# A gated cross-attention block on one core: the first tile's projections in plain float32, other load order and layouts, and some work put on other engines

## The diff under test

- The first tile's keys, values and queries are made by plain float32 matmuls (two per projection in place of six) straight from the staged weights; the splits of those weights come later (steps -4 to 3), for the second tile on. The output weights' low part is made on VectorE instead of GpSimd.
- The order of the weight chunks, the ring (6 in place of 4) and the point from which a buffer is free are other ones. The second tile's x is loaded by itself. Small vectors come in one load, the norm weights in one, and all weights lie in DRAM as they lie in a partition.
- The context comes transposed from DRAM, so TensorE no longer turns it; its high part is an ACT copy from SBUF of its own, its low part a DVE subtraction of its own.
- Gate and up weights are rounded in steps 2 to 5, straight into their place by VectorE, and their largest absolute value is reduced; a flag made of it (0 or NaN) is added to the feed-forward's input. Down weights are rounded in steps 6 and 7 as before.
- For the last tile the down projection takes `fuse` unsplit in float32, and VectorE adds the result to x. Output is stored by one DMA a tile in place of two.
- For the first tile the key sum and product move from GpSimd to VectorE.

```diff
-CHUNKS = [("kv", 0), ("kv", 1), ("kv", 2), ("q", 0), ("kv", 3), ("q", 1), ("q", 2), ("o", 0), ("q", 3),
-          ("gate", 0), ("o", 1), ("gate", 1), ("o", 2), ("o", 3), ("up", 0), ("up", 1), ("down", 0), ("down", 1)]
+CHUNKS = [("kv", 0), ("kv", 1), ("q", 0), ("kv", 2), ("kv", 3), ("q", 1), ("q", 2), ("q", 3),
+          ("o", 0), ("o", 1), ("o", 2), ("o", 3),
+          ("gate", 0), ("gate", 1), ("up", 0), ("up", 1), ("down", 0), ("down", 1)]
 FF_CHUNKS = [c for c in CHUNKS if c[0] in ("gate", "up", "down")]
...
-SPLIT_AT = {-4: [("kv", 0), ("kv", 1), ("kv", 2)], -3: [("q", 0)], -2: [("kv", 3)], -1: [("q", 1)],
-            0: [("q", 2), ("o", 0)], 1: [("q", 3), ("o", 1)], 2: [("o", 2)], 3: [("o", 3)]}
+WIDE = 4
+
+
+SPLIT_AT = {-4: [("kv", 0)], -3: [("kv", 1)], -1: [("kv", 2), ("kv", 3)],
+            0: [("q", 0), ("q", 1)], 1: [("q", 2), ("o", 0)], 2: [("q", 3), ("o", 1)], 3: [("o", 2), ("o", 3)]}
 SPLIT_ORDER = [c for at in sorted(SPLIT_AT) for c in SPLIT_AT[at] if c[0] != "o"]
-ROUND_AT = {0: 0, 2: 1, 3: 2, 4: 3, 5: 4, 6: 5}
+ROUND_AT = {2: 0, 3: 1, 4: 2, 5: 3, 6: 4, 7: 5}
...
 SHORT_OF_VECTOR = (3,)
 
-TABLES_AHEAD_OF = ("kv", 2)
-RING = 4
+RING = 6
...
-                    elif kind_before in ("kv", "q"):
+                    else:
                         sp.wait_ge(w_lo_ready, SPLIT_ORDER.index(CHUNKS[before]) + 1)
-                    else:
-                        sp.wait_ge(quant_done, FF_CHUNKS.index(CHUNKS[before]) + 1)
+                    if kind_before == "kv":
+                        sp.wait_ge(kv_made[KV_KINDS[i_before]], 1)
+                    elif kind_before == "q":
+                        sp.wait_ge(q_made, i_before + 1)
...
-
-            for r in range(2):
-                sp.dma_start(x_sb[r * LEN:(r + 1) * LEN, 0, :], x_by_half[1 - r][:, 0, :]).then_inc(x0_in, 16)
-            sp.dma_start(ctx_sb[:, 0, :], ctx_rows[:, 0, :]).then_inc(ctx_in_sem[0], 16)
-            sp.dma_start(const[:, :], constants).then_inc(const_in, 16)
+                    sp.dma_start(staged(n, FF), ff_parts[kind][i]).then_inc(chunk_in[n], 16)
+
+            def load_context(u, m):
+
+                if isinstance(u, int) and tile(u, m) == 0:
+                    sp.wait_ge(kv_made["v_ctx"], 1)
+                else:
+                    sp.wait_ge(xt_lo_ready, tile(u, m))
+                sp.dma_start(ctx_t[:, m, :, :].rearrange("p c n -> p (c n)").unsqueeze(1),
+                             ctx_cols[:, bass.ds(tile(u, m + 2), 1), :]).then_inc(ctx_in_sem[m], 16)
+
+            def store_tile(u, m):
+                sp.wait_ge(result_ready, tile(u, m) + 1)
+                sp.dma_start(out_rows[:, bass.ds(tile(u, m), 1), :], x1[:, m % 2, :].unsqueeze(1))\
+                    .then_inc(x1_free[m % 2], 16)
+
+            sp.dma_start(x_sb[:, 0, :], x_rows[:, 0, :]).then_inc(x0_in, 16)
+            sp.dma_start(const[:, C_ID:C_ID + P], constants[:, C_ID:C_ID + P]).then_inc(ident_in, 16)
+            sp.dma_start(ctx_t[:, 0, :, :].rearrange("p c n -> p (c n)"), ctx_cols[:, 0, :])\
+              .then_inc(ctx_in_sem[0], 16)
             load_chunk(0)
             load_chunk(1)
-            for n, w in enumerate((q_norm_w, k_norm_w)):
-                row = w.rearrange("(a d) -> a d", a=1)
-                sp.dma_start(rope[:, 2 * n, :], row.broadcast_to([P, DIM])).then_inc(small_in, 16)
-                for f in range(2):
-                    sp.dma_start(rope[:, 2 * n + 1, f * HALF:(f + 1) * HALF],
-                                 row[:, (1 - f) * HALF:(2 - f) * HALF].broadcast_to([P, HALF])).then_inc(small_in, 16)
-            sp.dma_start(k_w_col[:, :], k_norm_w.rearrange("(d a) -> d a", a=1)).then_inc(small_in, 16)
-            for n in range(2, RING):
+            sp.dma_start(rope[:, :, :].rearrange("p a n -> p (a n)"),
+                         norm_rows.rearrange("(a n) -> a n", a=1).broadcast_to([P, 4 * DIM])).then_inc(rows_in, 16)
+            sp.dma_start(const[:, 0:C_ID], constants[:, 0:C_ID]).then_inc(const_in, 16)
+            sp.dma_start(small[:, :], columns).then_inc(small_in, 16)
+            for n in range(2, 5):
                 load_chunk(n)
-            for n, w in enumerate((g_xattn, g_ffn)):
-                sp.dma_start(gates[:, n:n + 1], w.rearrange("(a n) -> a n", a=1).broadcast_to([P, 1]))\
-                  .then_inc(late_in, 16)
-            for n, w in enumerate((gate_scale, up_scale)):
-                sp.dma_start(ff_rows[n * FC:(n + 1) * FC, :], w.rearrange("(c p) -> c p", p=P)).then_inc(late_in, 16)
+            sp.dma_start(x_sb[:, 1, :], x_rows[:, 1, :]).then_inc(x1_in, 16)
+            sp.dma_start(ctx_t[:, 1, :, :].rearrange("p c n -> p (c n)"), ctx_cols[:, 1, :])\
+              .then_inc(ctx_in_sem[1], 16)
+            for n in range(5, RING + 2):
+                load_chunk(n)
             sp.dma_start(down_rows[:, :], down_scale.rearrange("(a n) -> a n", a=1).broadcast_to([P, HID]))\
-              .then_inc(late_in, 16)
-            sp.dma_start(ctx_sb[:, 1, :], ctx_rows[:, 1, :]).then_inc(ctx_in_sem[1], 16)
-            for n in range(RING, RING + 2):
-                load_chunk(n)
-            def load_context(u, m):
-
-                sp.wait_ge(xc_turned, tile(u, m) + 1)
-                sp.dma_start(ctx_sb[:, m, :].unsqueeze(1), ctx_rows[:, bass.ds(tile(u, m + 2), 1), :])\
-                  .then_inc(ctx_in_sem[m], 16)
-
-            def store_tile(u, m):
-                sp.wait_ge(result_ready, tile(u, m) + 1)
-                for r in range(2):
-                    sp.dma_start(out_by_half[1 - r][:, bass.ds(tile(u, m), 1), :],
-                                 x1[r * LEN:(r + 1) * LEN, m % 2, :].unsqueeze(1)).then_inc(x1_free[m % 2], 16)
-
+              .then_inc(down_rows_in, 16)
+            sp.dma_start(x_sb[:, 2:TILES, :], x_rows[:, 2:TILES, :]).then_inc(x_in, 16)
             load_context(0, 0)
-            for r in range(2):
-                sp.dma_start(x_sb[r * LEN:(r + 1) * LEN, 1:TILES, :], x_by_half[1 - r][:, 1:TILES, :])\
-                  .then_inc(x_in, 16)
             for n in range(RING + 2, len(CHUNKS)):
-                if n == CHUNKS.index(("o", 1)):
+                if n == CHUNKS.index(("gate", 1)):
                     load_context(0, 1)
                 load_chunk(n)
             with sp.Fori(1, TILES // 2 - 1) as u:
...
+            def native(dst, lhs, weights):
+
+                for i in range(KC):
+                    last = nc.tensor.matmul(dst, lhs(i), weights[:, i * GW:(i + 1) * GW], start=(i == 0),
+                                            stop=(i == KC - 1))
                 return last
...
                     for c in range(FC):
-                        if last_tile(u, ff_m) and c % 2 == 0:
-                            pe.wait_ge(fuse_hi_ready, tile(u, ff_m) * 3 + c // 2 + 1)
-                            pe.wait_ge(fuse_lo_ready, tile(u, ff_m) * 3 + c // 2 + 1)
+                        if last_tile(u, ff_m):
+                            if c % 2 == 0:
+                                pe.wait_ge(fuse_ready, tile(u, ff_m) * 3 + c // 2 + 1)
+                            last = nc.tensor.matmul(ff_bank(u, ff_m, piece)[:, 0:HID],
+                                                    fuse_part(u, ff_m, c // 2)[:, c % 2, :],
+                                                    w_down[:, c, :].bitcast(f32), start=(c == 0), stop=(c == FC - 1))
+                            continue
                         for a, part in enumerate((fuse_hi, fuse_lo)):
                             last = nc.tensor.matmul(ff_bank(u, ff_m, piece)[:, 0:HID], part[:, c, :], w_down[:, c, :],
                                                     start=(c == 0 and a == 0), stop=(c == FC - 1 and a == 1))
...
-                    pe.wait_ge(xt_lo_ready, t1 + 1)
-                    if isinstance(u, int) and t1 == 0:
+                    if first_tile(u, m + 1):
+                        n = CHUNKS.index(("kv", j))
+                        pe.wait_ge(chunk_in[n], 16)
+                        if kind.endswith("ctx"):
+                            pe.wait_ge(ctx_in_sem[0], 16)
+                            native(kv_bank(u, m + 1, j)[:, :], lambda i: ctx_t[:, 0, i, :], staged(n, CHUNK_COLS))\
+                                .then_inc(kv_made[kind], 1)
+                        else:
+                            pe.wait_ge(xt_hi_ready, 1)
+                            native(kv_bank(u, m + 1, j)[:, :], lambda i: xt_first[:, i, :], staged(n, CHUNK_COLS))\
+                                .then_inc(kv_made[kind], 1)
+                        return
+                    pe.wait_ge(xt_lo_ready, t1)
+                    if isinstance(u, int) and t1 == 1:
                         split = SPLIT_ORDER.index(("kv", j)) + 1
                         pe.wait_ge(w_hi_ready, split)
                         pe.wait_ge(w_lo_ready, split)
...
-                    if isinstance(u, int) and 0 <= step(u, k + 1) < GROUPS:
-                        split = SPLIT_ORDER.index(("q", step(u, k + 1))) + 1
```

(184 more changed lines are left out.)

112 lines of the change are left out of this document (51 added, 61 removed).

## The program it belongs to

```python
# attention: 16 query heads, 4 key/value heads of 128
h = layernorm(x)
q, k, v = h @ wq, h @ wk, h @ wv          # wq (256, 2048), wk and wv (256, 512)
kc, vc = ctx @ wk_ctx, ctx @ wv_ctx       # (256, 512) each
q, k, kc = rms_norm(q) * q_norm_w, rms_norm(k) * k_norm_w, rms_norm(kc) * k_norm_w
q, k = rope(q), rope(k)
scores = q @ concat(kc, k).T / sqrt(128) + causal mask on the own part
y = softmax(scores) @ concat(vc, v) @ wo  # wo (2048, 256)
x = x + tanh(g_xattn) * y
# feed-forward, weights rounded through float8_e4m3fn (a value out of range becomes NaN)
h = layernorm(x)
f = silu(h @ e4m3(gate_w) * gate_scale) * (h @ e4m3(up_w) * up_scale)   # (256, 768) each
x = x + tanh(g_ffn) * (f @ e4m3(down_w) * down_scale)                   # (768, 256)
```

## Where the time went without the edit

| what | value |
|---|---|
| time, median of 3 runs | 342.8 us (341.93 to 343.39) |
| the profiled execution | 343.61 us, its span 342.0 us |
| busy in the span: PE, DVE, ACT, POOL | 86%, 67%, 68%, 59% |
| mean granted clock of TensorE | 0.959 |
| 128x128 transpose of probs on PE, mean | 291 ns |
| 128x256 attention matmul in float32, mean | 389 ns |
| 128x512 query projection matmul in the split type, mean | 451 ns |
| split subtraction of 1024 columns on DVE, before 40 us / the one from 40 to 100 us | 1.2 us / 2.8 us |
| reciprocal of the row sums (one in each of the 32 steps): first, sixth, last | at 38.9, 94.97, 319.1 us |

### Profiler output for the unedited kernel

The page is one execution under the profiler, slowest core; times in us unless marked ns, Lnnn a source line. Parts: engine busy times, 40 slices in busy tenths (PEclk is TensorE's granted clock), DMA queues, the critical chain, the costliest instruction groups (busy, mean ns, idle before and its releaser), DMA issues.

```text
span 342.0 us, 6953 instructions
## 1 busy us (share of the span) xinstructions
PE 295.3 (86%) x2321; PEld 252.3 (74%) x2321; DVE 230.4 (67%) x480; ACT 231.9 (68%) x886; POOL 201.6 (59%) x193
## 2 busy tenths in 40 slices
PE   1566757599859999999999999999999999989872
PEld 0354546487738888888888888888888888778761
DVE  2546988977899547765776577656765765586352
ACT  3365766576435887788778877887788778776621
POOL 1055759987559646854685458545854585464223
PEclk9969889989878999999999999999999999999999
DMA  5694305040000000000010000000000000000000
GB/s 190 230 287 139 85 37 169 2 136 17 4 0 2 1 17 1 17 0 2 4 31 2 15 0 15 0 0 0 15 0 0 2 18 1 3 0 18 0 15 18
DMA packets 10818, 12.76 MB, mean 37 GB/s; under 512 B 1820, under 2 KB 8232, under 8 KB 10792
## 3 DMA queue, kind: packets, MB, share of 16 engines
q1 hardware_dynamic: 10792, 12.43, 12.2%
HBM read 11.38 MB, written 1.05 MB: 36 GB/s over the span
## 4 chain that ended last, share of the span: by engine, by line
PE 59%; DVE 11%; POOL 10%; issue 6%; ACT 5%; SPq 4%; DMA 3%; POOLq 0%; DVEq 0%
PE ps_y L410 10%; PE ps_kv L384 9%; PE ps_q L384 9%; PE ps_scores L557 6%; PE ps_attn L602 6%; PE ps_transposed L391 6%; PE ps_ff L440 5%; PE ps_probs L391 4%; DMA x_sb<-in_x_dram 3%; PE ps_ff L456 2%; POOL q_rot L1149 2%; POOL w_o_lo L1101 2%; PE ps_scores L552 2%; POOL w_ff L1112 2%; ACT probs L793 2%
## 5 line engine op out<-in xcount | busy, mean ns | idle before, releaser
L793 ACT ACTIVATE probs<-ps_scores,exp_bias,q_scale 128x128 f32<-128x128 f32 x128 | 56.9, 454 | 27.0 <-DVE exp_bias L1021 27.0
L1149 POOL TENSOR_TENSOR q_rot<-q_rot,q_sin 128x512 f32<-128x512 f32 x32 | 41.9, 1308 | 19.6 <-DVE q_sin L896 19.5
L1132 POOL TENSOR_TENSOR fuse_lo<-fuse,fuse_hi 128x256 fp32r<-128x256 f32 x22 | 16.1, 732 | 47.1 <-ACT fuse_hi L640 47.1
L1198 POOL TENSOR_TENSOR probs<-probs,row_inv 128x512 f32<-128x512 f32 x32 | 35.3, 1103 | 14.5 <-DVE row_inv L1080 14.4
L1096 POOL TENSOR_TENSOR q_scale<-ssq_eps,minus_half 128x4 f32<-128x4 f32 x32 | 36.9, 1153 | 9.8 <-DVE ssq_eps L1048 9.7
L410 PE MATMUL ps_y<-w_o_hi,ot_hi 128*128 128x256 f32 x128 | 38.5, 301 | 2.6 <-DVE ot_lo L903 2.6
L630 ACT ACTIVATE const<-ps_q 128x128 bf16<-128x128 f32 x128 | 33.9, 289 | 7.4 <-PE ps_q L384 6.9
L410 PE MATMUL ps_y<-w_o_hi,ot_lo 128*128 128x256 f32 x128 | 37.5, 293 | 0.0
L410 PE MATMUL ps_y<-w_o_lo,ot_hi 128*128 128x256 f32 x128 | 37.4, 293 | 0.0
L770 ACT ACTIVATE pt<-ps_probs 128x512 f32<-128x512 f32 x32 | 19.1, 598 | 22.3 <-PE ps_probs L391 22.2
L557 PE MATMUL ps_scores<-kt,qt 128*64 128x128 f32 x512 | 34.2, 277 | 0.0
(11 more groups left out here) (148 smaller groups left out, 913.5 us busy)
## 6 DMA issues: line engine op xcount, KB each, us to landing
stage<-in_L_xattn_wq_dram SPq DMA_DIRECT2D x4, 512.0 KB, 7.2
stage<-in_L_xattn_wo_dram SPq DMA_DIRECT2D x4, 512.0 KB, 4.1
ctx_sb<-in_ctx_dram SPq DMA_DIRECT2D x8, 128.0 KB, 2.2
out_dram<-x SPq DMA_DIRECT2D x16, 64.0 KB, 1.9
x_sb<-in_x_dram SPq DMA_DIRECT2D x2, 448.0 KB, 8.8
stage<-in_L_ffn_gate_w_dram SPq DMA_DIRECT2D x2, 384.0 KB, 3.2
stage<-in_L_ffn_up_w_dram SPq DMA_DIRECT2D x2, 384.0 KB, 3.0
stage<-in_L_ffn_down_w_dram SPq DMA_DIRECT2D x2, 384.0 KB, 3.8
```

The lines of the kernel that those rows point to most:

```text
L793: last = nc.scalar.activation(probs[:, i, :], ps_s[:, i * P:(i + 1) * P], ACT.Exp, bias=exp_bias[:, i:i + 1], scale=q_scale[:, k % 2, i:i ...
L1149: nc.gpsimd.tensor_tensor(q_rot[:, :, :], q_rot[:, :, :], q_sin[:, :, :], ALU.add)\
L1198: nc.gpsimd.tensor_tensor(probs[:, :, :], probs[:, :, :], row_inv[:, :].unsqueeze(2).broadcast_to([P, 4, P]), ALU.mult).then_inc(probs_rea ...
```

## Forecast, written ahead of the run

The prediction took TensorE to bound the kernel from its sixth step, with VectorE's wait for x and a busy GpSimd and VectorE costing time before. Sum: 342.8 - 11 + 2 - 3 - 2 = 329 us, between 320 and 337.

## Timing with the edit

Faster: a run takes 1.5% less time than it did.

The changed kernel takes 337.81 us (median of 4 runs, 336.12 to 338.94) against 342.55 us before, a ratio of 0.985 (95% interval 0.9825 to 0.9876). It is 1.5% faster; 329 us, 4% less, was forecast, and the measured time lies above the range.

What follows compares the result with a forecast made beforehand.

Steps and rivals of the forecast that it cites:

- the start: Way to the first softmax: VectorE waits for x's bulk load; early x puts first rotation at about 16 us, 11 us gained.
- the middle: From the sixth step, TensorE full: two context transposes fewer in each of seven tiles at 291 ns, 3 us gained.
- the first five steps: 39.00 to 94.97 us: GpSimd loses about 4 us a step, VectorE takes on subtractions and splits; 2 us longer.
- The 12 us from there to the first reciprocal: Chain from first rotation to first reciprocal: stays 12 us; two splits leave it, a key product moves onto VectorE.
- this part changes its limit and becomes no shorter: First five steps: GpSimd is relieved but VectorE takes its work, so no gain; taken as 2 us longer.
- The term put at nothing: Steps behind the first five: no term in the sum for them, though VectorE was said to round weights until the eighth step.
- The end: Kernel's end: ACT's 0.43 us and GpSimd's 0.73 us of the chain, a GpSimd addition and one store go; 2 us gained.
- The way to a slower kernel: VectorE, with 12 subtractions at 2.8 us in steps one to four, stretches eight steps to 13 us each: 347 us; slower 0.03.

## Review

### Why the prediction was wrong, and what it had right

**The outcome.** The kernel is faster, as forecast, by 4.7 us in place of 13.5. The main cause of the gain is that the first tile is projected in plain float32 from the staged weights. With those projections put back on split weights, and the load order, the separate x, the context's layout and the moved rounding left in, the first softmax comes at 41.2 us instead of 33.0 and the kernel takes 346.1 us instead of 337.8: slower than the 342.6 before. On that path no weight has to be copied by ScalarE and subtracted by VectorE before TensorE may use it. TensorE itself saves nothing: at full clock the four passes of a plain projection took it 1.7 us (from the start of one at 16.6 us to the start of the next at 18.3, in the trace after), the six of a split one 1.4 us. About 2.3 of the 8.2 us at the start are a lower clock: with split weights two projections ahead of the first softmax ran at 1.2 GHz, with plain ones TensorE's granted clock was 1.00 from 14 to 25 us. The gain that is missing against the forecast lies in the start (5.1 us less than forecast), the middle (7.2) and the three steps behind the fifth (2.7); the first five steps came out 5.7 us better.

**The start: 11 us forecast, 5.9 measured.** The step that failed is that VectorE's wait for the bulk load of x sets the first softmax, so that with an early x the first rotation would start at 16 us. In the kernel before, x alone loaded early brings the first softmax 2.2 us and the time 0.9 us. Right behind x stood the third weight chunk, which landed at 14.6 us in that run, and its split, and the first rotation came at 24.7 us. In the changed kernel the first rotation starts at 19.08 us, held first by the rope tables, whose load is issued behind two weight chunks and lands at 9.90 us. The 12 us from there to the first reciprocal did not stay either: it is 13.95 us. ScalarE makes two of the deferred copies (2 us, at 22.2 us) ahead of copying the turned queries and squaring the next ones, and the context's subtraction (1.38 us, at 28.59 us) stands right ahead of the first row maximum; which of the two counts for how much was not tried.

**The first five steps: 2 us longer forecast, 3.7 us shorter measured.** The prediction read GpSimd as full in these steps, from one window of 10 us (9.5 busy before, 3.8 after); over all five it was busy 43.2 of 56.0 us and lost 15.0 us, 3 a step where 4 were forecast. The step "this part changes its limit and becomes no shorter" was wrong. Relief of GpSimd counts: with only the four subtractions of the output weights put back on it the kernel takes 340.7 us, 2.9 us more. The same subtraction takes 2.38 us on GpSimd and 1.22 us on VectorE, so the move halves the work. Which of the first eight steps gain from it the profiles don't tell: the same five steps took 49.6 and 49.4 us in the two variants that alter only the context's handling, at a granted clock of 0.96 and 0.93 where the changed kernel had 0.90, so the 3.7 us of one execution may be off by 2 us or more. The term put at nothing is what comes behind: the stretch from the sixth to the ninth reciprocal takes 33.9 us where it took 31.2, at nearly the same clock (0.90 and 0.89), with VectorE busy 28.5 us in place of 23.8. The rounding, which now ends in the eighth step instead of the seventh, is the likely reason; that was not tried by itself.

**The middle: 3 us gained forecast, 4.2 us lost measured.** This is the largest miss. The step was that TensorE, full there, gains the time of two transposes in each of seven tiles, 291 ns each. Two things in it failed.

The price was too high. The 291 ns are the mean length of one record, and the records overlap. In the kernel before, the pair of transposes of x starts at 32.37 us and the pair of the context at 32.59: 0.11 us each at full clock, so that the term was worth 0.22 us a tile, 1.5 us in all.

And what replaced the transposes came later than they had. TensorE's busy time did not fall: over three tiles in the middle it was 103.6 us before, with no idle time, and is 104.0 after, with 2.6 us idle ahead of the key projection. With the context turned on TensorE again, and all else of the change left in, a tile's period is 34.6 us instead of 35.5 and the kernel takes 334.3 us, 3.5 us less than the changed one. The cause is a collision of VectorE and GpSimd. Out of PSUM the subtraction of 256 columns takes 0.41 us; the context's, both of whose operands lie in SBUF, takes 1.38 us: GpSimd started its sum of the queries, also on SBUF operands, 0.17 us before it, and the subtraction ends 0.29 us behind that sum. By the start times of TensorE's records, the key projection comes 1.04 us a tile later for it, the transposes give back 0.22, and slightly longer steps between the matmuls cost 0.16: together the 1.0 us of a tile.

With GpSimd told to wait for the context's subtraction, that one takes 0.42 us, but the period falls only to 35.0 us. The sum of GpSimd then collides with `exp_bias`, a VectorE operation on two SBUF operands of 4 columns: 0.76 to 0.81 us instead of 0.16. The exponentials and VectorE's part of the output projection follow from it, and by TensorE's start times that projection's first matmuls come 0.48 us a tile later behind the ones before them. The Trainium skill, page "SBUF — State Buffer", section "SBUF: two separate sides", states that VectorE and GpSimd share a port pair as an exclusive lock: of a VectorE operation with two SBUF inputs and a GpSimd operation that reads SBUF, the one that starts first holds it for its whole instruction. The traces agree, with 1.38 us beside GpSimd and 0.42 without.

**The end: 2 us forecast, 2.4 measured.** From the last reciprocal to the end the kernel took 22.9 us before and 20.4 after. From the last value of `fuse` to the scaling of the down projection's result it is 1.2 us instead of 2.2, as the copy and the subtraction are gone; the sum that follows costs 0.3 us less on VectorE (0.42 us) than it did on GpSimd; and from the issue of the store to the end it is 2.2 us instead of 3.3, with one store in place of two. This term was right in sense and size; its parts are read from the two traces and were not tried one by one.

**The way to a slower kernel** was given 0.03, by VectorE's load stretching eight steps to 13 us each. From the first to the ninth reciprocal they took 10.8 us each (119.1 less 33.0, by 8). It counted 12 subtractions of weights in four steps; the kernel has eight there.

### What to carry to other kernels

When a wait is to be removed, read what lands just behind it: here x alone was worth 2.2 us of a start that fell by 5.9, and what came next was a weight chunk and its split. Price work taken off a full TensorE by the distance between the starts of its records (0.11 us for a transpose here), not by their mean length (291 ns). It is worth nothing if its replacement ends later on another engine, so cost the replacement with the operand's place in mind: a VectorE operation that read PSUM and now reads two SBUF operands has to be priced beside the GpSimd operation that runs at that moment. Before you push the GpSimd operation back, look which two-operand VectorE operation it will meet there. And count how far behind a deferred load of work reaches, not only what it frees at the start.

### What the runs showed of the hardware

- A VectorE subtraction of 256 columns on two SBUF operands took 0.42 us alone and 1.38 us beside a GpSimd sum that had started 0.17 us earlier; it ended 0.29 us behind GpSimd's operation. `exp_bias`, 4 columns on two SBUF operands, took 0.16 us alone and 0.76 us beside the same sum, ending 0.03 us behind it. The scaling of `down_rows` (128x256, one SBUF tensor operand) shows the like: 2.38 us in the kernel before, where GpSimd had started a subtraction 0.2 us earlier, and 0.32 us after, where GpSimd started 0.16 us behind it.
- Two float32 transposes of 128x128 had records of 272 ns in the median, and at full clock one started every 0.11 us.
- A plain float32 projection (two matmuls of 512 columns, four passes in the records) took 1.7 us of TensorE at full clock, 0.3 us more than the six split matmuls, and it spares the copy and the subtraction of 1.1 and 1.2 us ahead of them.
- The same subtraction of 1024 columns took 2.38 us on GpSimd and 1.22 us on VectorE.
